# Eight blocks on one core: requests of the token stage, centring of the layernorms, and set-up work in other places

**Profile.** How to read it: one execution, slowest core, us unless ns; L and a number is a source line. 1 busy time by engine, 2 the same in 40 slices (tenths; PEclk the granted TensorE clock), 3 DMA queues, 4 the chain that set the end, 5 groups by cost and what they waited for, 6 DMA issues and landing times. The chain is left out here.

```text
span 2283.8 us, 43627 instructions
## 1 busy us (share of the span) xinstructions
PE 1647.3 (72%) x14668; PEld 1127.0 (49%) x14668; DVE 1665.4 (73%) x4251; ACT 1344.0 (59%) x3256; POOL 655.4 (29%) x1009
## 2 busy tenths in 40 slices
PE   3479995997645555655555798676666699999975
PEld 1278882443522222222223464465555478888843
DVE  3646666998779888988855555789999646566554
ACT  1138872443039999999963301179999456666630
POOL 1135553443200000000002222256666323333313
PEclk8689997997669999999987756889999789999985
DMA  5000002000000000000000000000000000000001
GB/s 146 1 8 15 15 10 93 28 28 1 1 5 1 1 1 1 1 1 1 1 1 0 0 0 0 1 10 10 10 9 10 1 1 1 1 2 1 1 1 41
DMA packets 28992, 26.40 MB, mean 12 GB/s; under 512 B 11170, under 2 KB 23120, under 8 KB 28672
## 3 DMA queue, kind: packets, MB, share of 16 engines
q1 hardware_dynamic: 27360, 22.26, 3.3%
q0 software_dynamic: 864, 1.43, 0.3%
q10 hardware_dynamic: 576, 0.26, 0.0%
HBM read 16.96 MB, written 2.34 MB: 8 GB/s over the span
## 5 line engine op out<-in xcount | busy, mean ns | idle before, releaser
L1395 PE MATMUL f_sum_ps<-f_value,f_cols 128*32 128x282 f32 x4096 | 271.2, 406 | 234.7 <-ACT f_value L1411 216.7
L1395 PEld LDWEIGHTS f_sum_ps<-f_value,f_cols 128*32 128x32 f32 x4096 | 121.6, 110 | 384.3 <-ACT f_value L1411 268.4
L1411 ACT ACTIVATE f_value<-f_sin_at 128x4512 f32<-128x4512 int16 x64 | 252.9, 3951 | 11.1 <-DVE f_sin_at L1450 11.1
L1411 ACT ACTIVATE f_value<-f_cos_at 128x4512 f32<-128x4512 int16 x64 | 252.9, 3951 | 0.0
L349 POOL TENSOR_TENSOR a_ln_sq<-a_ln_cent 128x282 f32<-128x282 f32 x26 | 17.1, 656 | 605.0 <-DVE a_ln_cent L368 605.0
L1442 DVE TENSOR_SCALAR f_angle<-normed,f_scale,f_shift 128x2256 int16<-128x2256 f32 x128 | 180.1, 1449 | 0.0
L777 PE MATMUL f_s_ps<-f_k_all,f_qbd 128*128 128x141 f32 x576 | 98.7, 311 | 96.0 <-ACT f_prob L854 86.6
L1893 POOL TENSOR_TENSOR a_prob<-a_prob,a_rinv 128x384 f32<-128x384 f32 x96 | 79.5, 828 | 247.8 <-DVE a_rinv L2062 247.8
L2015 ACT ACTIVATE a_prob<-a_s_ps,a_negmax 128x141 f32<-128x141 f32 x288 | 105.3, 375 | 76.0 <-DVE a_negmax L2050 73.8
L777 PEld LDWEIGHTS f_s_ps<-f_k_all,f_qbd 128*128 128x128 f32 x576 | 79.3, 200 | 118.8 <-ACT f_prob L854 70.1
L1450 DVE TENSOR_SCALAR f_sin_at<-f_angle 128x4512 int16<-128x4512 int16 x64 | 85.4, 1335 | 42.1 <-ACT f_value L1411 41.7
(11 more groups left out here) (364 smaller groups left out, 4521.6 us busy)
## 6 DMA issues: line engine op xcount, KB each, us to landing
m_share<-expert_share SPq DMA_DIRECT2D x8, 512.0 KB, 6.9
m_w<-in_m_w SPq DMA_DIRECT2D x16, 256.0 KB, 2.8
f_qbd<-f_q_all SPq DMA_DIRECT2D x256, 8.8 KB, 1.8
a_qbd<-a_q_all SPq DMA_DIRECT2D x128, 17.6 KB, 1.9
out_h<-h SPq DMA_DIRECT2D x4, 564.0 KB, 4.3
tok_x<-in_x SPq DMA_DIRECT2D x4, 512.0 KB, 10.0
h<-in_txt POOLq DMA_DIRECT2D x1, 1232.0 KB, 12.0
w_f_we<-in_f_we SPq DMA_DIRECT2D x1, 1024.0 KB
```

What stands on the lines that cost most here:

```text
L1395: mm = pe.matmul(sum_ps[j % 2][q][32 * p:32 * (p + 1), 0:N], cols[:, j, r, cs], value[a % 3][:, i, t0:t0 + N], start=(r == 0 and cs == 1), ...
L1411: act.activation(value[a % 3][:], at[k % 2][:], ACT.Sin, bias=-math.pi, scale=STEP).then_inc(value_made, 1)
```

**Timings so far.**

| | us |
|---|---|
| median of 3 runs | 2287.45 (2287.28 to 2287.95) |
| the profiled execution, and its span | 2285.53, 2283.8 |
| busy: PE, DVE, ACT, POOL | 1647.3, 1665.4, 1344.0, 655.4 |
| mean granted TensorE clock | 0.887 of full speed |

**Computes.**

```python
h = tok(x)                        # noisy linear layers, gate g*tanh(softplus(g)), W3, position table
h = concatenate([h, txt], axis=1)
h = h + attention0(layernorm(h));   h = h + experts0(layernorm(h))        # top-2 experts
h = h + window_attention(layernorm(h))
h = h + trig_ffn(layernorm(h))    # sin/cos by table index, 64 frequencies, weighted sums, silu
h = h + decay_retrieval(layernorm(h))   # v_w = basis@vc.T, o_w = basis@oc.T, decay**distance
h = h + sparse_attention(layernorm(h)); h = h + wide_attention(layernorm(h))
h = h + gated_expert(layernorm(h))      # one of 16 experts per sequence: gate*(x@We[e] + be[e])

def layernorm(x, eps=1e-05):
    m = mean(x, axis=-1); v = var(x, axis=-1)
    return (x - m) / sqrt(v + eps)
```

**Patch.** The token stage gets a buffer for each chunk, asks for all four ahead of w3, b3, the position table and the weights of later blocks, and takes in the constants and the clearing of normed, the latter on GpSimd. VectorE computes the expert shares after the second pair is mixed. In the layernorms TensorE multiplies by the identity less 1/128, so PSUM holds centred values; ScalarE copies them to SBUF and squares the even pieces, and VectorE subtracts nothing. In the trig block GpSimd prepares the columns and does two of the four last additions. The small matrices and the decays of the retrieval are prepared in the block that makes the unit heads. In the last block the bias joins the addition of each expert's product.

```diff
-        x = [sb(f"x{s}", [P, 2, CHUNK]) for s in range(2)]
+        x = [sb(f"x{c}", [P, 2, CHUNK]) for c in range(CH)]
...
                 load_layer(sp, 0)
-                sp.dma_start(w3[:], dram["w3"]).then_inc(small_in, 16)
-                sp.dma_start(b3[:], dram["b3"]).then_inc(small_in, 16)
-                sp.dma_start(pe_tab[:], dram["pe"]).then_inc(small_in, 16)
                 for c in range(CH):
-                    if c == 2:
-                        for name in core.weight_names:
-                            sp.dma_start(core.w[name][:], dram[name]).then_inc(core.weights_in, 16)
-                    if c >= 2:
-                        sp.wait_ge(proj, c - 1)
-                    sp.dma_start(x[c % 2][:], dram["x"][:, :, c * CHUNK:(c + 1) * CHUNK]).then_inc(x_in[c % 2], 16)
+                    sp.dma_start(x[c][:], dram["x"][:, :, c * CHUNK:(c + 1) * CHUNK]).then_inc(x_in[c], 16)
+                sp.dma_start(w3[:], dram["w3"]).then_inc(late_in, 16)
+                sp.dma_start(b3[:], dram["b3"]).then_inc(late_in, 16)
+                sp.dma_start(pe_tab[:], dram["pe"]).then_inc(late_in, 16)
+                for name in core.weight_names:
+                    sp.dma_start(core.w[name][:], dram[name]).then_inc(core.weights_in, 16)
...
+                pool.memset(core.h[:, TOK:TOKPAD], 0.0)
+                pool.memset(core.normed[:], 0.0)
+                pool.wait_ge(core.weights_in, 16 * core.n_weights)
+                pool.tensor_scalar(core.centre[:], core.w["ident"][:], 1.0 / P, None, ALU.subtract)
                 pool.wait_ge(share_step, 5)
...
-                    if pair == CH // 2 - 1:
-                        expert_shares()
...
                         ve.tensor_tensor(gate[s][:], gate[s][:], u[s][:], ALU.mult).then_inc(mixed, 1)
+                    if pair:
+                        expert_shares()
+                    else:
+                        ve.wait_ge(late_in, 16 * LATE)
...
-                        pe.matmul(mean_ps[k % 2][:, 0:N], core.mean_mat[:], of_pair(pair(u, k)),
+                        if n >= 2 and k % 2 == 0:
+                            pe.wait_ge(sq_act, 2 * unit0 + n // 2)
+                        pe.matmul(cent_ps[k % 2][:, 0:N], core.centre[:], of_pair(pair(u, k)),
                                   start=True, stop=True).then_inc(mean_made, 1)
...
             @block.scalar
             def _(act):
+                def centre(u):
+                    for k in range(PAIRS):
+                        act.wait_ge(mean_made, pair0 + PAIRS * u + k + 1)
+                        if k % 2 == 0:
+                            if u >= 2:
+                                act.wait_ge(var_made, unit0 + u - 1)
+                            act.activation(sq[u % 2][:, k], cent_ps[k % 2][:, 0:N], ACT.Square).then_inc(sq_act, 1)
+                        act.activation(cent[u][:, k], cent_ps[k % 2][:, 0:N], ACT.Copy).then_inc(cent_made, 1)
...
             @block.vector
             def _(ve):
-                def centre(u):
-                    for k in range(PAIRS):
-                        ve.wait_ge(mean_made, pair0 + PAIRS * u + k + 1)
-                        ve.tensor_tensor(cent[u][:, k], of_pair(pair(u, k)), mean_ps[k % 2][:, 0:N],
-                                         ALU.subtract).then_inc(cent_made, 1)
-
...
-                for u in range(UNITS + 2):
-                    if u >= 2:
-                        reciprocal(u - 2)
-                    if u < UNITS:
-                        centre(u)
-                    if u >= 2:
-                        scale(u - 2)
+                for u in range(UNITS):
+                    reciprocal(u)
+                    ve.wait_ge(cent_made, pair0 + PAIRS * (u + 1))
+                    scale(u)
...
-                    if k == 0:
-                        ve.memset(cols[:], 0.0).then_inc(set_up, 1)
-                        ve.wait_ge(set_up, 11)
-                        for r in range(R):
-                            for cs, name in ((0, "f1_attn_cos"), (1, "f1_attn_sin")):
-                                op = ve.tensor_copy(cols[:, :, r, cs, R * cs + r], W[name][:, QUAD * r:QUAD * (r + 1)])
-                        op.then_inc(set_up, 1)
...
-                for n in range(CHUNKS * BANKS):
+                for n in range(BANKS, CHUNKS * BANKS):
                     ve.wait_ge(e_made, n + 1)
-                    part = slice(n * GROUPS * N, (n + 1) * GROUPS * N)
-                    ve.tensor_tensor(core.h[:, part], core.h[:, part], core.normed[:, part], ALU.add)
...
+                    add_part(ve, n)
+
+            @block.gpsimd
+            def _(pool):
+                pool.memset(cols[:], 0.0).then_inc(cols_made, 1)
+                pool.wait_ge(cols_made, 1)
+                for r in range(R):
+                    for cs, name in ((0, "f1_attn_cos"), (1, "f1_attn_sin")):
+                        op = pool.tensor_copy(cols[:, :, r, cs, R * cs + r], W[name][:, QUAD * r:QUAD * (r + 1)])
+                op.then_inc(cols_made, 1)
+                for n in range(BANKS):
+                    pool.wait_ge(e_made, n + 1)
+                    add_part(pool, n)
...
+                pe.matmul(inv_ps[0][:, 0:P], W["a2_basis"][:], W["a2_vc"][:], start=True, stop=True)
+                pe.matmul(inv_ps[0][:, P:2 * P], W["a2_oc"][:], W["a2_basis"][:], start=True, stop=True).then_inc(w_made, 1)
+                pe.wait_ge(w_sb, 2)
                 pe.wait_ge(x_made, SLOTS)
                 units(pe, body)
...
                     act.activation(inv[:], n_ps[:, 0:N], ACT.Sqrt).then_inc(root_made, 1)
+
+                act.activation(log_decay[:], W["a2_decay"][:], ACT.Exp, scale=-1.0).then_inc(decay_made, 1)
+                act.wait_ge(decay_made, 3)
+                act.activation(log_decay[:], log_decay[:], ACT.Ln).then_inc(decay_made, 1)
+                act.wait_ge(decay_made, 4)
+                for h in range(HEADS):
+                    a = act.activation(decay[:, h], W["a2_distance"][:], ACT.Exp, scale=log_decay[0:HALF, h:h + 1])
+                a.then_inc(decay_made, 1)
...
                 units(ve, body)
+                ve.wait_ge(decay_made, 1)
+                ve.tensor_scalar(log_decay[:], log_decay[:], 1.0, None, ALU.add).then_inc(decay_made, 1)
+                ve.wait_ge(decay_made, 2)
+                ve.reciprocal(log_decay[:], log_decay[:]).then_inc(decay_made, 1)
+                ve.wait_ge(decay_made, 5)
+                ve.tensor_tensor(decay[:], decay[:], W["a2_later"][:].unsqueeze(1).broadcast_to([HALF, HEADS, 2, SEQ]), ALU.mult)
...
-                ve.tensor_tensor(res, res, biases[:].unsqueeze(2).broadcast_to([P, BATCH, SEQ]), ALU.add).then_inc(v, 1)
-                ve.wait_ge(v, 16)
...
-                        ve.tensor_tensor(h_b, h_b, y_ps[s][:, 0:SEQ], ALU.add).then_inc(h_made, 1)
+                        ve.scalar_tensor_tensor(h_b, y_ps[s][:, 0:SEQ], biases[:, ds(b, 1)], h_b, ALU.add, ALU.add).then_inc(h_made, 1)
```

More of the change, by code:

```diff
@@ L109, in tokens_of_patches @@
         small_in = sem("small_in")
-        x_in = [sem(f"x_in{s}") for s in range(2)]
+        x_in = [sem(f"x_in{c}") for c in range(CH)]
+        late_in, cleared = sem("late_in"), sem("cleared")
         text_in = sem("text_in")
@@ L120, in tokens_of_patches @@
         y_ready = sem("y_ready")
-        SMALL = 13
+        SMALL, LATE = 10, 3
         def load_layer(eng, l):
@@ L156, in _ @@
                 pool.wait_ge(text_in, 16)
-                pool.wait_ge(core.weights_in, 16 * core.n_weights)
             @block.scalar
@@ L182, in projections @@
                     for s in range(2):
-                        pe.wait_ge(x_in[s], 16 * (pair + 1))
+                        c = 2 * pair + s
+                        pe.wait_ge(x_in[c], 16)
                         if pair:
@@ L187, in projections @@
                             for k in range(2):
-                                mm = pe.matmul(out[:], noise[:, l, k], x[s][:, k], start=(k == 0), stop=(k == 1))
+                                mm = pe.matmul(out[:], noise[:, l, k], x[c][:, k], start=(k == 0), stop=(k == 1))
                         mm.then_inc(proj, 1)
@@ L197, in _ @@
                             pe.wait_ge(y_ready, 4 * (pair - 1) + s + 3)
+                        else:
+                            pe.wait_ge(late_in, 16 * LATE)
                         pe.wait_ge(mixed, 2 * pair + s + 1)
@@ L202, in _ @@
             def _(ve):
+                ve.memset(core.mean_mat[:], 1.0 / P)
+                ve.memset(core.eps[:], EPS)
+                ve.memset(core.first_row[:], 0.0).then_inc(cleared, 1)
+                ve.wait_ge(cleared, 1)
+                for k in range(4):
+                    ve.memset(core.first_row[32 * k:32 * k + 1, :], 1.0)
                 ve.wait_ge(small_in, 16 * SMALL)
@@ L286, in layernorm @@
         std = [sb(f"std{u}", [P, N]) for u in range(UNITS)]
-        mean_ps = [ps(f"mean{s}", [P, 512]) for s in range(2)]
```

(56 more changed lines are left out.)

**Effect.** Faster: a run takes 2.2% less time than it did.

The changed kernel takes 2236.72 us, median of 4 runs (2230.09 to 2237.93), for 2287.36 us before, also of 4 runs; the ratio is 0.9777, 95% interval 0.9764 to 0.9789. The profiled execution took 2237.93 us with a span of 2236.2 us, 47.6 us less than the span before. The medians differ by 50.6 us. The mean granted TensorE clock is 0.891 of full speed, for 0.887. Runs of one changed kernel spread over up to 8 us, so what a single part is worth is read from the lengths of stages and not from totals.

The account below looks back on a forecast made before the run. VectorE, or what it waits for, was taken to set the end of every stage the change touches. Gains of 15 + 21 + 8 + 2.5 + 4.5 = 51 us gave 2236 us, range 2222 to 2252.

Parts of the forecast that it names:

- Layernorms: Seven layernorms: centring of the last two units leaves VectorE, first root about 1 us later; 3 us each, 21 us gained.
- The way to the slower side: ScalarE's six activations per unit limit layernorms and VectorE holds up GpSimd's trig column preparation: 2293 us; chance of slower 0.02.
- Token stage: Start of kernel: 9 us from earlier requests and no position table wait, 5 from third chunk, 1 from shares: 15 us.
- the third chunk's wait: Token stage: the third chunk is no longer waited for, so most of 6.15 us before first projected patches goes, 5 us.
- the share term: Token stage: 1 us of expert shares moves into a wait.
- Trig block: Clearing, copies and gap no longer delay the second sine, 5.5 us; two of four additions leave VectorE, 2.5 us.
- the other direction: Trig block's start: VectorE holds up GpSimd's preparation of the columns for most of it; part of the slower case, 2293 us.
- Retrieval: Separate block of some 8 us goes; logarithm, exponentials and product return behind the last unit for about 5 us: 2.5 us gained.
- Bias: Last block: 4.86 us of VectorE goes and GpSimd's first two weights start the loop earlier: 4.5 us gained.

**Why the prediction was right in its sum and off in four of its five terms.**

Predicted were 2236 us (2222 to 2252), measured 2236.72 us. The main cause of the gain is that VectorE no longer centres in the layernorms, as ScalarE moves the centred values: with the layernorms put back alone the kernel took 2258.53 us, 21.8 us more. The second is the token stage, where requests leave earlier and less is awaited: with it put back alone the kernel took 2246.32 us, and its first layernorm started 11.8 us later.

- **Layernorms, 21 us forecast, 20.9 in the two traces.** The reason held: centring stood on VectorE between a reciprocal and a multiplication in two of the four units. In the first layernorm the two units' stretches went from 7.26 and 5.69 us to 4.30 us each. The first reciprocal came 1.2 us later behind the first product (9.87 for 8.71 us), as forecast, since ScalarE's copies and squares now run ahead of the first root. The kernels' eight layernorms alone differ by 19.5 us (228.9 and 209.4); the other 1.4 us lie in the rest of the same stretches. With the centring product kept but VectorE copying, the kernel took 2257.84 us: who does the work counts, not its form. The way to the slower side, ScalarE as the layernorms' limit, did not come: it was busy 11.4 of the first one's 28.4 us, for 6.8 before.
- **Token stage, 15 us forecast, 12.9 measured.** The forecast took 9 us for earlier requests and the position table that is no longer awaited; TensorE's first product came 8.35 us earlier (18.63 for 26.98). The two parts were worth more, 6.6 us for the first request (0.80 for 7.42) and 4.2 for what follows it until VectorE's work starts, but 2.5 us were given back: GpSimd's clear of normed held an operation of VectorE for 2.76 us instead of 0.29. With that clear put behind VectorE's work, TensorE started at 16.12. With the clearing ahead of the requests and on VectorE again, but the order and the waits as changed, it started at 22.74, still 4.2 us before the old time. Behind TensorE's first product, the third chunk's wait and the expert shares in front of the second pair gave 5.8 us, for 5 and 1 forecast. The shares did move into a wait of VectorE, which fell from 1.57 to 0.52 us. What the forecast left out is what follows them on GpSimd: the request that stores them now leaves at 62.34, and behind its landing (64.17) GpSimd drained for 1.54 us. The next stage started 1.6 us after VectorE was done, for 0.3 before, and more than the share term was lost again. Where the shares came ahead of the second pair, that gap was 0.3 us once more.
- **Trig block, 8 us forecast, 5.1 measured.** The forecast was 5.5 us for the clearing of the columns that leaves VectorE and 2.5 us for two additions. The second sine lost its wait of 5.7 us, and the additions gave 2.4. Not seen was that GpSimd's clear of the columns, 3.51 us, holds VectorE's second operation for 3.25 us instead of 0.20, which puts the first sine 3.1 us later. The prediction named only the other direction, GpSimd held up by VectorE, and only as a way to the slower side. Both occur: with the clear in pieces the first sine came 1.8 us earlier in the block, but GpSimd's 32 column copies then waited for VectorE's large operations, ScalarE idled 9.87 us, the block took 8.2 us more, and the kernel took 2241.51 us.
- **Retrieval, 2.5 us forecast, 4.7 measured.** The forecast was a separate block of some 8 us gone and about 5 us of decays back behind the last unit. The first gave 7.2 us up to the first product, and the second cost 5.0, both near the forecast. The missing term is the loop over units: from first product to last unit it took 73.8 us for 76.3. Before, ScalarE came to it from exponentials, and each of its 8 turns held two table loads of 1283 ns; in the changed kernel ScalarE comes from the layernorm's root, and the loop holds none. With the exponentials put ahead of the loop, the 16 loads were back and the loop took 79.7 us, 0.9 us of it from ScalarE's late entry and some from a lower granted clock (0.82 for 0.85). Between the kernel before and the changed one, at 0.86 and 0.85, seven turns took 60.9 and 58.1 us, and the loads are the difference between them that these runs show.
- **Bias, 4.5 us forecast, 4.0 measured.** The forecast was that VectorE's bias addition of 4.86 us goes and GpSimd, slow beside it, starts the loop over experts earlier. GpSimd's first two weights took 5.27 us beside the addition and now take 0.40 us each, and the rest of the kernel is 4.0 us shorter. The term was a little too large. No run puts the bias back alone.

So the exact sum is partly luck: three terms were too high by 5.5 us together, one too low by 2.2, and the medians differ by 3 us more than the spans. Where totals differ by under 5 us, the lengths of stages decide here: the variant with exponentials ahead had the lower median (2232.47) and the longer stage.

**What to carry to other kernels.**

Where an engine sits in a chain between two other engines, give the part that needs no result of the chain to an engine that idles, and check by a variant whether the form of the work or its place gave the gain. Before moving a clear or a copy to GpSimd, look at what VectorE does in that very stretch: place it where VectorE idles, and keep many small copies away from VectorE's long operations. Store early what GpSimd has to store, as its landing and its drain must be over before the engines meet. When set-up with exponentials is moved, look at which table ScalarE holds when it enters the next loop.

**What the runs showed of the hardware.**

- A clear on GpSimd held some operations of VectorE until it was over: 2.76 us for 0.29, and 3.25 for 0.20. It did not hold all: at the start of the same two clears, a SCALAR_TENSOR_TENSOR of VectorE took 0.42 us (0.43 before) and another 0.23 us (0.23 before). The other way round, small GpSimd copies of 0.18 us took 1.31 us beside VectorE operations of 1.33 us. The Trainium skill, "SBUF — State Buffer", section "SBUF: two separate sides", states that the pair of ports shared by the two is an exclusive lock that the first to start keeps for the whole instruction; of VectorE's operations it names those in a 2-port performance mode, and those with two inputs in SBUF only against a GpSimd operation that reads SBUF. That VectorE and GpSimd each held the other for a whole instruction agrees with it; in which mode these operations ran no row here shows. That the lock is kept by instruction fits the clear in eight pieces, where VectorE's operations got in between: five of them took 0.27 to 0.48 us each, for 0.13 to 0.21 without a clear beside them.
- A table load on ScalarE took 1283 ns in every group of loads. In a loop of copies and roots there were two loads in each of 8 turns where ScalarE came from exponentials, and none where it came from a root. The Trainium skill, "ScalarE: Activation LUTs", section "What ACT_TABLE_LOAD costs", gives about 1283 ns for the load itself, and these rows agree.
- GpSimd's DRAIN at the end of the token stage, directly behind its wait for the store of the expert shares, took 1.53 to 1.54 us in four traces; in the changed kernel the store had landed at 64.17 and the DRAIN went from 64.36 to 65.90.
- The same instructions outside the changed stage took 3.8 us less (1.7 ahead of it and 2.1 behind) in the run with the exponentials ahead than in the changed kernel.
